# Table stores of a routed stage in four lots, and POOL's selections ahead of a block's last additions

### What is the reference?

```python
xn = _layernorm(x, axis=-1)
x = x + _L0_attn_ref(xn, Wq, Wk, Wv, Wo) + _L0_ffn_ref(xn, gate_w, w_gate_up, w_down, ws_gate_up, ws_down)
...
topk_w, topk_idx = jax.lax.top_k(probs, K)
flat_e = topk_idx.reshape(-1)
pos = jnp.take_along_axis(jnp.cumsum(oh, axis=0) - 1, flat_e[:, None], axis=1)[:, 0]
valid = pos < C
slot = jnp.where(valid, flat_e * C + pos, E * C)
buf = jnp.zeros((E * C + 1, h), x.dtype).at[slot].set(x[tok_idx])
...
scores = jnp.einsum('bqkgd,bskd->bkgqs', q, k) * scale
scores = jnp.where(causal, jnp.finfo(scores.dtype).min, scores)
attn = jax.nn.softmax(scores, axis=-1)
out = jnp.einsum('bkgqs,bskd->bqkgd', attn, v)
```

### What does the change do?

In stage one, POOL sends the first six stores of a chunk when its slots are there. The next three lots of six wait for the third, seventh and eleventh product of the next chunk. In the last chunk the stores go out in two halves, and the second half waits until the first has landed. In stage two, where the fourth step of a block of four is followed by a diagonal step, the second of the two last additions moves one step later in POOL's program, behind that step's selections.

```diff
-            def store_entries(c):
-                pool.wait_ge(slots_done, c + 1)
-                pool.sem_inc(pool_pass, 1)
-                for i in range(NT):
+            def store_entries(tiles):
+                for i in tiles:
                     for k in range(TOPK):
                         nc.gpsimd.indirect_dma_start(
                             t["tab"], bass.IndirectOffsetOnAxis(ap=slot[:, i, k:k + 1], axis=0),
...
             with pool.Fori(0, NC - 1) as c:
-                store_entries(c)
+                pool.wait_ge(slots_done, c + 1)
+                pool.sem_inc(pool_pass, 1)
+                store_entries([0])
+                for i in range(1, NT):
+                    pool.wait_ge(acc_done, c * NACC + NACC + 4 * i - 1)
+                    pool.sem_inc(pool_pass, 1)
+                    store_entries([i])
                 pool.wait_ge(tab_out, c * (16 * NT * TOPK) + 16 * NT * TOPK)
                 pool.sem_inc(pool_pass, 1)
-            store_entries(NC - 1)
+            pool.wait_ge(slots_done, NC)
+            pool.sem_inc(pool_pass, 1)
+            store_entries(range(NT // 2))
+            pool.wait_ge(tab_out, 16 * NT * TOPK * NC - 8 * NT * TOPK)
+            store_entries(range(NT // 2, NT))
...
+        def fourth(f, pr):
+
+            return f + 4 + (pr if f + 4 in diag else 0)
+
...
-                            elif k in (f + 3, f + 4):
-                                pool.wait_ge(exp_done, bg * NU + GROUP * (k - 1) + 2 * pr + 2 + R)
-                                pool.wait_ge(add_done, ADDS * G + 2 * (k - f - 3) + pr + 1)
-                                nc.gpsimd.tensor_tensor(acc4, acc4, prb[:, (2 * (k - 1) + pr) % RP],
+                            elif k == f + 3 or k == fourth(f, pr):
+                                n = f + 2 if k == f + 3 else f + 3
+                                pool.wait_ge(exp_done, bg * NU + GROUP * n + 2 * pr + 2 + R)
+                                pool.wait_ge(add_done, ADDS * G + 2 * (n - f - 2) + pr + 1)
+                                nc.gpsimd.tensor_tensor(acc4, acc4, prb[:, (2 * n + pr) % RP],
                                                         ALU.add).then_inc(add_done, 1)
```

### What did one profiled run look like?

How to read it: one execution, slowest core, us unless ns; L and a number is a source line. 1 busy time by engine, 2 the same in 40 slices (tenths; PEclk the granted TensorE clock), 3 DMA queues, 4 the chain that set the end, 5 groups by cost and what they waited for, 6 DMA issues and landing times. The chain is left out here.

```text
span 3960.3 us, 56437 instructions
## 1 busy us (share of the span) xinstructions
PE 3643.3 (92%) x19856; PEld 2255.2 (57%) x19856; DVE 2354.1 (59%) x5384; ACT 1631.7 (41%) x3341; POOL 2080.3 (53%) x1604
## 2 busy tenths in 40 slices
PE   7888988898888799999999999999999999999789
PEld 5666766676666555555545455545555554554267
DVE  5334443354433344487778777877787777875134
ACT  3122221222211111165556565656565655655511
POOL 1322233222233222277787777877787778778800
PEclk9889988899998899999999999999999999999989
DMA  5222322232221499801221122112210221020086
GB/s 161 72 90 74 109 84 72 74 104 87 93 72 61 134 301 302 237 16 47 52 49 30 33 52 49 32 32 52 51 40 22 52 52 39 22 55 7 10 294 225
DMA packets 228172, 340.55 MB, mean 86 GB/s; under 512 B 65088, under 2 KB 75968, under 8 KB 227968
## 3 DMA queue, kind: packets, MB, share of 16 engines
q1 hardware_dynamic: 197232, 307.77, 25.4%
q0 software_dynamic: 17920, 12.82, 1.6%
q10 hardware_dynamic: 12816, 17.33, 1.2%
HBM read 217.15 MB, written 120.35 MB: 85 GB/s over the span
## 5 line engine op out<-in xcount | busy, mean ns | idle before, releaser
L1337 ACT ACTIVATE prb<-sps 128x512 f32<-128x512 f32 (+3 forms) x2560 | 1187.9, 539 | 782.1 <-PE sps L1435 748.7
L1360 DVE TENSOR_REDUCE mx<-mps 128x1 f32<-128x512 f32 x1440 | 939.6, 681 | 174.5 <-PE mps L1417 174.4
L1281 POOL TENSOR_TENSOR rows<-rows,prb 128x1024 f32<-128x1024 f32 x384 | 905.7, 2387 | 0.0
L390 POOL DMA_INDIRECT tab_s<-pay,slot x384 | 377.7, 983 | 976.6 <-DVE tokf L674 856.4
L1449 PE MATMUL ops<-prb,vst 128*32 128x512 f32 (+3 forms) x5120 | 599.8, 540 | 29.4 <-POOL prb L1267 28.9
L1363 DVE CUSTOM_DVE_ANT_0 mps<-mps,bias 128x256 f32<-128x256 f32 (+1 forms) x960 | 489.5, 523 | 223.4 <-PE mps L1417 223.2
L1276 POOL TENSOR_TENSOR rows<-prb 128x1024 f32<-128x1024 f32 x192 | 454.0, 2386 | 165.5 <-ACT prb L1337 165.5
L1417 PE MATMUL mps<-x_lo,w_lo 96*128 96x512 f32 (+2 forms) x1280 | 487.6, 387 | 8.7 <-DVE mx L1360 3.3
L1435 PE MATMUL sps<-w_lo,x_lo 97*128 97x512 f32 (+2 forms) x1280 | 476.8, 393 | 17.1 <-ACT prb L1337 17.1
L1435 PE MATMUL sps<-w_hi,x_hi 97*128 97x512 f32 (+2 forms) x1280 | 483.3, 389 | 9.8 <-ACT prb L1337 8.0
L730 PE MATMUL acc<-x_hi,w_hi 128*128 128x512 f32 x1088 | 434.9, 400 | 12.0 <-DVE qk_lo L576 8.0
(11 more groups left out here) (169 smaller groups left out, 4285.2 us busy)
## 6 DMA issues: line engine op xcount, KB each, us to landing
wgu<-in_e_gu SPq DMA_DIRECT2D x24, 1408.0 KB, 6.6
rows<-in_x SPq DMA_DIRECT2D x16, 1024.0 KB
xn_s<-rows SPq DMA_DIRECT2D x16, 1024.0 KB, 5.1
y_sb<-in_x SPq DMA_DIRECT2D x16, 1024.0 KB
q_hi_s<-qk_hi SPq DMA_DIRECT2D x16, 1024.0 KB, 4.2
q_lo_s<-qk_lo SPq DMA_DIRECT2D x16, 1024.0 KB, 6.6
base<-y_sb SPq DMA_DIRECT2D x16, 1024.0 KB
w_hi<-q_hi_s SPq DMA_DIRECT2D x64, 256.0 KB, 4.4
```

The lines of the kernel that those rows point to most:

```text
L390: nc.gpsimd.indirect_dma_start(t["tab"], bass.IndirectOffsetOnAxis(ap=slot[:, i, k:k + 1], axis=0), pay[:, i, k, :], None, bounds_check=E ...
L1281: nc.gpsimd.tensor_tensor(acc4, acc4, prb[:, (2 * (k - 1) + pr) % RP], ALU.add).then_inc(add_done, 1)
L1337: nc.scalar.activation(prb[:, (2 * k + h // 2) % RP, h % 2, q0:CH], sps[:, (GROUP * k + h) % R, q0:CH], ACT.Exp, scale=SCALE).then_inc(exp ...
L1360: V.tensor_reduce(mx[:, h * NKT + qt, j:j + 1], mps[:, n % R, 0:wr], AX.X, ALU.max).then_inc(mred_done, 1)
```

### What were the times without the change?

| | before |
|---|---|
| time, median of 3 runs (lowest to highest) | 3957.03 us (3955.51 to 3959.78) |
| the profiled execution: time / span | 3962.08 us / 3960.3 us |
| busy: TensorE / VectorE / ScalarE / POOL | 92% / 59% / 41% / 53% |
| mean granted TensorE clock | 0.959 of full speed |

### What happened to the run time?

New time over old: 0.9314, so faster.

| | before | after |
|---|---|---|
| time, median | 3957.81 us | 3686.51 us (3685.0 to 3687.39) |
| ratio to before, 95% interval | | 0.9314 (0.9298 to 0.933) |
| span of the profiled execution | 3960.3 us | 3683.2 us |
| mean granted TensorE clock | 0.959 | 0.99 |

What follows compares the result with a forecast made beforehand. The prediction took stage one to be bound by TensorE's products, losing time in POOL's store bursts. It summed 148 us there and 14 us in stage two to 162 us, from 3957 to 3795 us, between 3750 and 3900.

Steps and rivals of the forecast that it cites:

- the engines lack neither data nor bandwidth in the run: Stage one's store burst: engines lack instructions instead; TensorE busy 2.51 of 8 us at a DMA share of 0.02.
- a lot of six ends before an engine runs dry: Stage one: four lots of six stores last about 8 us each, short enough that no engine starves.
- the lack of instructions that the prediction saw: Stage one's burst: engines idle for want of instructions; 90.5 us idle ahead of the down projection's first form, mostly issue.
- the 11 us of a run that the prediction read: Second disturbed chunk of stage one: TensorE was fully busy until about 11 us after the burst began.
- The price of an undisturbed chunk: Stage one: a chunk of 318 matmuls costs about 70 us when nothing starves, against an average period of 82.6 us.
- At stake: Stage one: 15 periods between chunks times 12.6 us lost in each, 189 us.
- The share of it that returns: Stage one: 148 us of the 189 us at stake were counted on as saved.
- Stage two: POOL's selections put ahead of one addition a block return about half of TensorE's 28.9 us wait, 14 us.
- The forecast of the slower case: Stage one: any lot starves engines at once, losing 21 us a chunk, about 4085 us; chance of slower 0.07.

### Why the time fell by more than predicted

**The main cause.** While POOL sends its 24 indirect stores of a chunk in one run of 31 us, TensorE, VectorE and ScalarE start late what they could start, and TensorE waits for the other two as well. Cutting the run into lots of six removes this, and lots and pauses matter, not the place. With the four lots left where the run had been, and only 2 us of landing between them, the kernel took 3681.9 us, as little as with the full change (3686.5 us). With the run left whole and moved among the next chunk's products it took 3987.6 us, more than the 3961.5 us of the kernel before beside it. The kernel before shows the same by itself: in three of its 16 chunks POOL made a pause of 3 us of its own within the run. Where that pause fell after ten stores, TensorE was busy for 32.1 of the run's 33.3 us (from 837.4 us on); in the unbroken run from 753.8 us on it was busy for 19.5 of 30.6 us. Where it fell after three stores, 21 followed in a row, and TensorE was idle for 12 us as in an unbroken run. In the 15 chunk periods TensorE's idle time fell from 156 to 7 us and its busy time by 78 us, as its clock stayed at the upper of its two levels (1.2 and 2.4 GHz).

**What the prediction had right.** It said that the engines lack neither data nor bandwidth in the run, and that a lot of six ends before an engine runs dry. The trace bears this out: in the run TensorE was at first busy and then idle, at a DMA share of 0.02, and with lots of six it has no wait put down to issue in the periods from 100 us on. Part of the idle time is something else than the lack of instructions that the prediction saw: of TensorE's 148 us between 100 and 1273 us, 41.5 us are put down to VectorE's late additions, and 62 us in all lie ahead of a product's first matmul, where it can wait for another engine. TensorE was also fully busy for longer than the 11 us of a run that the prediction read, for 13.6 us at the least. A store takes POOL 0.97 us in the median before and after, so the change brought no cost of its own.

**What it had wrong: the size, 162 us for 271.** Four terms were too small, and they add up.

1. The price of an undisturbed chunk. It was scaled to 70 us from a stretch of 84 us with 382 matmuls, in which TensorE was idle for 2.2 us. That stretch held the stores of one chunk as well, and TensorE could go on because it was one of the chunks in which POOL paused by itself. An undisturbed period measures 68.2 us, and one before 83.3 us instead of 82.6. At stake were 15 x 15.2 = 228 us, not 189.
2. The share of it that returns. The prediction counted 148 of 189 us, a discount of 41 us with no row behind it. All of it came back: the changed kernel's TensorE was idle for 0.4 us between 100 and 1045 us. This and the first term are the largest, about 40 us each.
3. The last chunk was left out. It has its own run of 24 stores, which the change cuts in two, and it became 22 us shorter (96.3 to 74.0 us).
4. Stage two. Half of TensorE's 28.9 us of waiting for selections was expected back. The wait fell to 3.9 us, and stage two became 30 us shorter. With this part undone the kernel took 3718.2 us and TensorE waited 30.0 us again. An addition takes POOL 2.4 us and a selection 0.4 us, so a selection that stands behind one addition less comes 2.4 us earlier, and that was more than 33 of the 34 waits, which were mostly about 0.8 us. Beyond these waits the stage's TensorE was busy for 1998.7 us in place of 2004.4 us, with the same 12899 instructions.

39 + 41 + 22 + 16 us make 118 us beyond the 162, so 280 us; the experts' stage gave 3 us back, and the spans differ by 277.

**The forecast of the slower case.** It held that any lot might starve the engines at once. That fails: with lots of six TensorE had no wait put down to issue in the periods from 100 us on, and even of two lots of twelve the first left it fully busy. But twelve in a row are already too many: with two lots of twelve and one landing of 2 us between them the kernel took 0.9715 of the time before, with 13 us between them 0.9496, and with lots of six 0.9294. The delay builds up within a run. VectorE was late by 3.9 us at 10.8 us into a run, and TensorE stalled after 13.6 to 20 us of it in the 13 chunks of the kernel before whose run is unbroken in the trace, six times after 15.7 us, and there it waited for a late addition of VectorE.

The Trainium skill, "Advanced Engine Details and Errata", section "Engine Queue Depths", gives TensorE a queue of 64 instructions and VectorE and ScalarE queues of 8. The order in which the engines stall agrees with it, VectorE first and TensorE last; no run here shows the queues themselves. In the second of two lots of twelve with only 2 us between, TensorE mostly waited for the other two: 67.2 us for ScalarE's copy of the gate's product and 24.3 us for VectorE's additions, against 17.8 us put down to its own issue.

**Open.** Which resource a run of stores takes from the other engines is not known; that it is their instruction dispatch is argued from the late starts and not shown. The DMA queues are nearly idle in a run (a share of 0.04 over the one from 753.8 us on), and the trace of the kernel before records no transfer of instructions between 131.8 and 1290.4 us, so none that it shows can have held up the chunks between. A busy POOL alone is not enough either: in stage two it was busy for 1626 of 2076 us, and no wait of TensorE there is put down to issue.

### What carries over to other kernels?

When several engines stop at once with "issue" or "remote" as the releaser, at a DMA share near zero, look for what POOL sends just then; here a run of indirect stores of 31 us cost 15 to 19 us each time, in the kernel before about a third of it as busy time, mostly at the lower clock. Look also at the wait in the program ahead of an instruction that comes late: a gap put down to "issue" was in part a wait for another late engine. Cut such a run into short lots with a pause in between: for lots of six, waiting 2 us for the lot's own landing was enough, and no place in the loop had to be found. Count a stall's price from the period of the same work undisturbed, its clock included, and for every repetition, the last one too.

### What did the runs show of the hardware?

A store of 128 rows of 8 bytes costs POOL 0.97 us and comes every 1.28 us, at a DMA share of 0.02; with such stores in unbroken runs TensorE was idle for 156 us of 1250 us, and for 7 us of 1022 us in lots. It is not a matter of how many are sent: 24 stores a chunk left TensorE without any idle time between 100 and 1045 us in lots of six with 2 us between, and cost up to 19 us a chunk in one run (87.1 against 68.2 us). A pause of 2 us was enough between lots of six, and not between lots of twelve, where the chunk took 79 us.
